# Second FFN product of token groups 1 to 7 as seven half-size products, with the FFN inputs kept in DRAM

### What is the reference?

```python
# per core: x [4096, 1024]; LN_EPS = 1e-5
def _L0_attn_ref(x, Wqkv, bqkv, Wout, bout):
    qkv = einsum('btd,de->bte', x, Wqkv) + bqkv
    q, k, v = split(qkv, 3, axis=-1)
    q = q / norm(q); k = k / norm(k)
    kv = sum(k * v, axis=-2, keepdims=True)
    return einsum('btd,de->bte', q * kv, Wout) + bout

def _L0_ffn_ref(x, ln1_g, ln1_b, w1, b1, ln2_g, ln2_b, w2, b2):   # hidden size 4096
    h = layer_norm(x, ln1_g, ln1_b)
    h = einsum('bsd,hd->bsh', h, ternary_quant(w1)) + b1
    h = gelu(h)
    h = layer_norm(h, ln2_g, ln2_b)
    return einsum('bsh,dh->bsd', h, ternary_quant(w2)) + b2

x = x + _L0_attn_ref(_layernorm(x), ...)
x = x + _L0_ffn_ref(_layernorm(x), ...)
```

### What does the change do?

In groups 1 to 7 the second product is split in 2 x 2 x 2 halves (tokens, hidden features, output features) and computed as seven products of half size in Winograd's form of Strassen's scheme. Each is done in two parts of 128 tokens, 16 matmuls each. The four combinations of the weight quarters (`t1` to `t4`, fp8) are made once on VectorE during group 0's tail, the four of `h4T` (`s1` to `s4`, bf16) on VectorE in each group after its last chunk. The sums of products are formed by leaving a PSUM bank accumulating, and `take` adds the bank to the residual after each of the 14 parts. The token statistics come after the third part and, on VectorE, after the four sums. To make room for `s1`, `s2` and `t1` to `t4` in SBUF, `z1T` of groups 2 to 7 is stored to DRAM after the second stage and loaded again, one group at a time, into two slots; `z1T` is laid out by group. Group 0 keeps the full product.

```diff
...
@@ -74,6 +75,13 @@
+    esZ = ExitStack()
+    esZ.enter_context(nc.sbuf_tensor("pad_zring", [128, 2 * 4096], BF16))
+    s12 = [esZ.enter_context(nc.sbuf_tensor(f"s{i + 1}", [128, 16 * 256], BF16))
+           for i in range(2)]
+    tw = [esZ.enter_context(nc.sbuf_tensor(f"t{i + 1}", [128, 16 * 512], FP8))
+          for i in range(4)]
+    esZ.close()
     z1T = sb("z1T", [128, 8 * T], BF16)
@@ -140,7 +148,7 @@
     sbC("pad_w1q2", [128, 8 * H], FP8)
-    sbC("pad_w2q", [128, 32 * D], FP8)
+    w2h = sbC("w2h", [128, 16 * D], BF16)
     h4T = sbC("h4T", [128, 32 * 512], BF16)
@@ -171,10 +179,12 @@
     y1p1 = p3.enter_context(nc.psum_tensor("y1p1", [128, 512], F32))
-    p3.enter_context(nc.psum_tensor("pad_z3", [128, 512], F32))
+    pe5 = p3.enter_context(nc.psum_tensor("pe5", [128, 512], F32))
     y2p = [p3.enter_context(nc.psum_tensor(f"y2p{i}", [128, D], F32)) for i in range(2)]
...
     y1p = [y1p0, y1p1]
+    bk = {"a": y2p[0][:, 0:512], "b": y2p[0][:, 512:1024], "c": y2p[1][:, 0:512],
+          "d": y2p[1][:, 512:1024], "e": pe5[:, :]}
...
@@ -269,6 +282,11 @@
+    def ready_order(g):
+        return [4 * g + i for i in ((0, 1, 2, 3) if g == 0 else (0, 2, 1, 3))]
+
+    W_READY = (10, 11, 13, 14)
+
     def qblock(s, e, i):
@@ -291,10 +309,33 @@
+    h4v = h4T[:, :].rearrange("p (m k) -> p m k", m=32)
+    w2v = w2q[:, :].rearrange("p (m e) -> p m e", m=32)
+    a11, a12 = h4v[:, 0:16, 0:256], h4v[:, 16:32, 0:256]
+    a21, a22 = h4v[:, 0:16, 256:512], h4v[:, 16:32, 256:512]
+    b11, b12 = w2v[:, 0:16, 0:512], w2v[:, 0:16, 512:1024]
+    b21, b22 = w2v[:, 16:32, 0:512], w2v[:, 16:32, 512:1024]
+    s1, s2 = (s[:, :].rearrange("p (m k) -> p m k", m=16) for s in s12)
+    s3 = a21
+    s4 = w2h[:, :].rearrange("p (m k) -> p m k", m=32)[:, 0:16, 256:512]
+    t1, t2, t3, t4 = (t[:, :].rearrange("p (m e) -> p m e", m=16) for t in tw)
+
     def kbuf(j):
...
-    z1T3 = z1T[:, :].rearrange("p (c t) -> p c t", c=8)
+    def zcol(g, c):
+        return z1T[:, g * 4096 + c * 512:g * 4096 + (c + 1) * 512]
+
+    def zblk(t, c):
+        o = (t // 4) * 4096 + c * 512 + (t % 4) * 128
+        return z1T[:, o:o + 128]
+
+    def ztile(t):
+        g3 = z1T[:, (t // 4) * 4096:(t // 4 + 1) * 4096].rearrange("p (c k) -> p c k", c=8)
+        return g3[:, :, (t % 4) * 128:(t % 4 + 1) * 128]
+
+    def zslot(g):
+        return z1T[:, (g % 2) * 4096:(g % 2 + 1) * 4096]
@@ -327,12 +368,25 @@
             b2l.inc(sy.dma_start(out=beta2b[:, :], in_=b2_d.broadcast_to([128, D])), 16)
-            for t in range(NT):
-                sy.wait_ge(od.h, t + 1)
-                ost[t % 4].inc(sy.dma_start(out=rows(out_d, t), in_=x2slot(t)), 16)
-                if t + 4 < NT:
-                    sy.wait_ge(ost[t % 4].h, 16 * (t // 4 + 1))
-                    x2l[t % 4].inc(sy.dma_start(out=x2slot(t), in_=rows(x2_d, t + 4)), 16)
+            sy.wait_ge(zev.h, NT)
+            for g in range(2, NG):
+                zsp.inc(sy.dma_start(out=z_d[g * 128:(g + 1) * 128, :],
+                                     in_=z1T[:, g * 4096:(g + 1) * 4096]), 16)
+            sy.wait_ge(zsp.h, 16 * (NG - 2))
+            for g in range(NG):
+                if g + 2 < NG:
+                    sy.wait_ge(y1d.h, 32 * (g + 1))
+                    zl[g % 2].inc(sy.dma_start(out=zslot(g),
+                                               in_=z_d[(g + 2) * 128:(g + 3) * 128, :]), 16)
+                for k, t in enumerate(ready_order(g)):
+                    if g == 0:
+                        sy.wait_ge(od.h, k + 1)
+                    else:
+                        sy.wait_ge(wev.h, 14 * (g - 1) + W_READY[k])
+                    ost[t % 4].inc(sy.dma_start(out=rows(out_d, t), in_=x2slot(t)), 16)
+                    if t + 4 < NT:
+                        sy.wait_ge(ost[t % 4].h, 16 * (t // 4 + 1))
+                        x2l[t % 4].inc(sy.dma_start(out=x2slot(t), in_=rows(x2_d, t + 4)), 16)
             for k in range(4):
...
@@ -779,8 +833,10 @@
                 k = 32 * g + m
-                if m == 0:
+                if m == 0 and g < 2:
                     te.wait_ge(zev.h, 4 * g + 4)
+                if m == 0 and g >= 2:
+                    te.wait_ge(zl[g % 2].h, 16 * (g // 2))
                 if k == 0:
@@ -790,25 +846,81 @@
                                    lhsT=w1q[:, c * H + m * 128:c * H + (m + 1) * 128],
-                                   rhs=z1T[:, c * T + g * 512:c * T + (g + 1) * 512],
+                                   rhs=zcol(g if g < 2 else g % 2, c),
                                    start=(c == 0), stop=(c == 7))
...
-            def y2_mm(g, i):
-                t = 4 * g + i
+            def y2_mm(t):
                 if t >= 2:
...
                 for m in range(32):
-                    if i == 0:
-                        te.wait_ge(h4d.h, 32 * g + m + 1)
+                    if t == 0:
+                        te.wait_ge(h4d.h, m + 1)
                     for hh in range(2):
                         mm = te.matmul(out=y2p[t % 2][:, hh * 512:(hh + 1) * 512],
-                                       lhsT=h4T[:, m * 512 + i * 128:m * 512 + (i + 1) * 128],
+                                       lhsT=h4T[:, m * 512 + t * 128:m * 512 + (t + 1) * 128],
                                        rhs=w2q[:, m * D + hh * 512:m * D + (hh + 1) * 512],
...
                 y2d.inc(mm)
+
+            def token_sums(g):
+                te.wait_ge(aqd.h, 32 * g + 32)
+                te.wait_ge(asd.h, 32 * g + 32)
+                for i in range(4):
+                    te.matmul(out=mis[:, 24 + i:25 + i],
+                              lhsT=accs[:, (g % 2) * 512 + i * 128:(g % 2) * 512 + (i + 1) * 128],
+                              rhs=onesf[:, 0:1], start=True, stop=True)
+                    mm = te.matmul(out=mis[:, 28 + i:29 + i],
+                                   lhsT=accq[:, (g % 2) * 512 + i * 128:(g % 2) * 512 + (i + 1) * 128],
+                                   rhs=onesf[:, 0:1], start=True, stop=True)
+                smm.inc(mm)
+
+            def product(bank, left, p, right, opens):
+                for m in range(16):
+                    mm = te.matmul(out=bk[bank], lhsT=left[:, m, p * 128:(p + 1) * 128],
+                                   rhs=right[:, m, :], start=(opens and m == 0), stop=(m == 15),
+                                   skip_group_check=not opens)
+                wpm.inc(mm)
+
+            def y2_winograd(g):
+                e0 = 14 * (g - 1)
+                if g == 1:
+                    te.wait_ge(od.h, 4)
+                    te.wait_ge(twd.h, 4)
+                else:
+                    te.wait_ge(wev.h, e0)
+                te.wait_ge(h4d.h, 32 * g + 16)
+                product("b", a11, 0, b11, True)
+                te.wait_ge(h4d.h, 32 * g + 32)
+                product("a", a12, 0, b21, True)
+                te.wait_ge(s1d.h, g)
+                product("c", s1, 0, t1, True)
+                token_sums(g)
+                product("d", a11, 1, b11, True)
+                product("e", a12, 1, b21, True)
+                te.wait_ge(s2d.h, g)
+                te.wait_ge(wev.h, e0 + 1)
+                product("b", s2, 0, t2, False)
+                te.wait_ge(wev.h, e0 + 2)
+                product("a", s1, 1, t1, True)
+                te.wait_ge(s3d.h, g)
+                te.wait_ge(wev.h, e0 + 6)
+                product("b", s3, 0, t3, False)
+                te.wait_ge(wev.h, e0 + 4)
+                product("d", s2, 1, t2, False)
+                te.wait_ge(s4d.h, g)
+                te.wait_ge(wev.h, e0 + 3)
+                product("c", s4, 0, b22, False)
+                te.wait_ge(wev.h, e0 + 8)
+                product("b", a22, 0, t4, False)
+                te.wait_ge(wev.h, e0 + 9)
+                product("d", s3, 1, t3, False)
+                te.wait_ge(wev.h, e0 + 7)
+                product("a", s4, 1, b22, False)
+                te.wait_ge(wev.h, e0 + 12)
+                product("d", a22, 1, t4, False)
@@ -825,19 +937,13 @@
                             bcm.inc(mm)
-                y2_mm(g, 0)
-                te.wait_ge(aqd.h, 32 * g + 32)
-                te.wait_ge(asd.h, 32 * g + 32)
-                for i in range(4):
-                    te.matmul(out=mis[:, 24 + i:25 + i],
-                              lhsT=accs[:, (g % 2) * 512 + i * 128:(g % 2) * 512 + (i + 1) * 128],
-                              rhs=onesf[:, 0:1], start=True, stop=True)
-                    mm = te.matmul(out=mis[:, 28 + i:29 + i],
-                                   lhsT=accq[:, (g % 2) * 512 + i * 128:(g % 2) * 512 + (i + 1) * 128],
-                                   rhs=onesf[:, 0:1], start=True, stop=True)
-                smm.inc(mm)
-                for i in range(1, 4):
-                    y2_mm(g, i)
+                if g == 0:
+                    y2_mm(0)
+                    token_sums(0)
+                    for t in range(1, 4):
+                        y2_mm(t)
```

(129 more changed lines are left out.)

### What did one profiled run look like?

One profiled execution on the slowest core, in us unless ns is written; L12 is line 12 of the kernel. 1 busy time (PEld: TensorE's weight loads), 2 busy tenths in 40 slices (PEclk: granted clock), 3 DMA queues, 4 the chain that ended last, 5 costly groups with the idle time before them and its releaser, 6 DMA issues.

```text
span 1502.2 us, 22587 instructions; the slowest of 8 cores (1494.4 to 1502.2 us)
## 1 busy us (share of the span) xinstructions
PE 1429.4 (95%) x6848; PEld 659.8 (44%) x6948; DVE 964.5 (64%) x1536; ACT 735.9 (49%) x1142; POOL 752.7 (50%) x453
## 2 busy tenths in 40 slices
PE   5899799989999898999999999999999999999998
PEld 2444344434444443444444444444444444444443
DVE  3677669838989886842942942952952952962961
ACT  2376668668777764621721731731731730730730
POOL 2234233356565553751961960960960970970870
PEclk9999899999999999999999999999999999999999
DMA  9599999547687752002002002002002002002001
GB/s 189 143 260 274 271 275 291 194 130 247 203 242 222 219 196 99 1 29 84 1 29 85 1 29 84 1 30 84 1 26 87 1 17 88 10 15 86 13 14 44
DMA packets 53121, 162.01 MB, mean 108 GB/s; under 512 B 6149, under 2 KB 6153, under 8 KB 53001
## 3 DMA queue, kind: packets, MB, share of 16 engines
q10 hardware_dynamic: 29810, 84.53, 18.6%
q1 hardware_dynamic: 18584, 67.65, 13.2%
q0 software_dynamic: 4608, 8.39, 3.6%
HBM read 135.37 MB, written 33.55 MB: 112 GB/s over the span
## 4 chain that ended last, share of the span: by engine, by line
PE 76%; DMA 10%; DVE 5%; DVEq 3%; issue 3%; ACT 2%; POOL 1%; ACTq 1%; POOLq 0%; SPq 0%
PE y1p L791 30%; PE y2p L807 29%; DMA wst<-w1t 6%; PE kvps L650 5%; PE patt L750 4%; PE q0ps L695 2%; PE q1ps L695 2%; DMA wkv<-wqkv 2%; DVE z1T L976 1%; DMA wst<-w2t 1%; DVEq L992 1%; DVEq L855 1%; DVE xr L988 1%; DMA xr<-x 1%; DVE stA L854 1%
## 5 line engine op out<-in xcount | busy, mean ns | idle before, releaser
L791 PE MATMUL y1p<-z1T,w1q 128*128 128x512 bf16 x2001 | 454.0, 381 | 9.0 <-ACT h4r L607 5.2
L417 POOL TENSOR_TENSOR accq<-accq,sqb 128x512 f32<-128x512 f32 x248 | 423.0, 1706 | 51.1 <-ACT sqb L595 18.1
L807 PE MATMUL y2p<-w2q,h4T 128*128 128x512 fp8e4 x2048 | 444.6, 379 | 0.0
L607 ACT ACTIVATE h4r<-y1p,cols_sb,mc 128x512 bf16<-128x512 f32 x256 | 197.0, 770 | 331.1 <-PE y1p L791 323.2
L1029 DVE TENSOR_SCALAR h4T<-h4r,cols_sb 128x512 bf16<-128x512 bf16 x256 | 297.8, 1163 | 51.2 <-ACT h4r L607 50.7
L791 PEld LDWEIGHTS y1p<-z1T,w1q 128*128 128x128 fp8e4 x2048 | 195.0, 98 | 267.8 <-issue 49.8
L807 PEld LDWEIGHTS y2p<-w2q,h4T 128*128 128x128 bf16 x2048 | 200.5, 98 | 239.7
L650 PE MATMUL kvps<-wkv,z1T 128*128 128x512 bf16 x999 | 231.1, 387 | 1.3 <-issue 0.2
L595 ACT ACTIVATE sqb<-h4r 128x512 f32<-128x512 bf16 x256 | 160.3, 626 | 89.1 <-POOL accq L417 88.7
L1049 DVE SCALAR_TENSOR_TENSOR x2r<-y2p,sB,x2r 128x1024 f32<-128x1024 f32 x32 | 41.1, 1284 | 233.9 <-PE y2p L807 233.3
L414 POOL COPY accq<-sqb 128x512 f32<-128x512 f32 x8 | 7.0, 877 | 347.6 <-ACT sqb L595 347.6
(11 more groups left out here) (102 smaller groups left out, 1138.6 us busy)
## 6 DMA issues: line engine op xcount, KB each, us to landing
xr<-x SPq DMA_DIRECT2D x64, 512.0 KB, 5.7
wst<-w1t ACTq DMA_DIRECT2D x52, 512.0 KB, 7.1
wst<-w2t ACTq DMA_DIRECT2D x32, 512.0 KB, 6.2
x2scr<-xr ACTq DMA_DIRECT2D x32, 512.0 KB, 4.0
wst<-w2t ACTq DMA_DIRECT2D x64, 256.0 KB, 4.2
x2r<-x2scr SPq DMA_DIRECT2D x32, 512.0 KB, 3.3
out<-x2r SPq DMA_DIRECT2D x32, 512.0 KB, 2.6
wst<-w1t ACTq DMA_DIRECT2D x24, 256.0 KB, 4.7
```

The source lines that it names most:

```text
L417: aqd.inc(gp.tensor_tensor(out=a, in0=a, in1=b, op=ALU.add))
L607: gld.inc(sc.activation(out=h4r[:, (m % 4) * 512:(m % 4 + 1) * 512], in_=y1p[m % 2][:, :], func=AF.Gelu, scale=mc[:, 0:1], bias=cols[:, C_ ...
L791: mm = te.matmul(out=y1p[m % 2][:, :], lhsT=w1q[:, c * H + m * 128:c * H + (m + 1) * 128], rhs=z1T[:, c * T + g * 512:c * T + (g + 1) * 51 ...
L807: mm = te.matmul(out=y2p[t % 2][:, hh * 512:(hh + 1) * 512], lhsT=h4T[:, m * 512 + i * 128:m * 512 + (i + 1) * 128], rhs=w2q[:, m * D + hh ...
```

### What were the times without the change?

| | |
|---|---|
| time, median of 3 runs | 1503.96 us (1501.13, 1503.96, 1519.87) |
| profiled execution, slowest core | span 1502.2 us |
| spans of the 8 cores | 1494.4 to 1502.2 us |
| TensorE matmul busy | 1429.4 us (95%) |
| VectorE busy | 964.5 us (64%) |
| ScalarE busy | 735.9 us (49%) |
| GpSimd busy | 752.7 us (50%) |
| chain that ended last, TensorE's share | 76%, of it y1p 30%, y2p 29% of the span |
| DMA | 162.01 MB, mean 108 GB/s |

### Faster or slower?

The edit cost 3.1% of the run time.

The changed kernel takes 1550.74 us (median of 4 runs) beside 1502.97 us for the kernel before (median of 4 runs): ratio 1.0309, 95% interval 1.0285 to 1.0333, slower by 3.1%. One run in each of these sets, 1575.44 and 1519.87 us, fell into a slower state of the chip, and the ratio is taken from the other, fast runs alone. Spans of the eight cores in the profiled run are 1538.8 to 1550.4 us, and the mean granted TensorE clock is 0.964 and 0.965 on the two dies where it was 0.987 and 0.986.

A forecast was written before the change was run, and what follows sets the result against it. TensorE was taken to bound the kernel. Per group, 6.9 us saved against 9 stall plus 2 smaller waits gave 30 us more, plus some 5 in group 0; sums back to back gave even; between them 1522 us, range 1466 to 1546.

The forecast's parts named there:

- The matmuls saved: Second FFN product on TensorE: each of seven groups falls from 256 to 224 matmuls, 6.9 us less, 48.6 us in all.
- The wait of 9 us: TensorE's stall for the first take if VectorE and GpSimd alternate: take near 29 us after the turn, wanted at 20.
- The price of a sum: One VectorE sum of 128x4096 bf16: between 1.7 and 4.3 us by rows, taken at 2.2.
- Group 0's extra: Some 5 us more in group 0 for the weight differences.
- turn by turn: VectorE and GpSimd alternate after the turn: 9 us stall plus 2 against 6.9 saved, 4 us more a group, 30 in all.
- sums back to back: VectorE's four sums run without alternating with GpSimd: stall nearer 6 us a group, and the change is even.
- small waits: TensorE's smaller waits, besides the 9 us stall for the first take: 2 us.
- The way to a faster kernel: Sums don't meet GpSimd, take there at 20 us, about 1 us stall a group: 43 us off, 1461; over 2% faster 0.16.

### Why was the prediction right and where it was wrong?

The measured time is 1550.7 us, the forecast was 1522 with a range up to 1546. The direction was right; of the 47.8 us that the kernel lost, the forecast had 18. The likeliest outcome in the forecast was a time within 2% of the kernel before.

**The main cause.** In seven groups TensorE stands still for 9 us because four sums on VectorE and four residual additions on GpSimd come at the same moment and hold each other up, one operation at a time. With the additions left out the kernel took 1484.3 us beside 1504.5 for the kernel before, with the sums left out 1482.8 us, with both there 3.1% more than before. In the profile a sum of 4096 bf16 columns takes 2.28 us with no full addition beside it and 4.25 to 4.43 us with one, and an operation on four numbers a partition takes 0.16 us alone and 2.2 us.

**What held.** The matmuls saved, 6.9 us a group: the mean record of a matmul stayed at 379 ns wherever it didn't follow the wait, and with either load taken away the group was 3.6 us shorter than before (110.08 against 113.68 us). The forecast that the first addition of a product to the residual, `take`, would come near 29 us after the start of the group's second product, if VectorE and GpSimd take turns: it began at 28.8 and ended at 29.5. The wait of 9 us, measured at 8.7 to 9.0. The price of a sum, taken at 2.2 us: 2.28. The Trainium skill, "VectorE: DVE Perf Modes", mode 2x_1P, was cited for two elements a cycle on 16-bit tensors; the 2.28 us for 4096 columns, 0.56 ns a column, agree: adding a PSUM tile to the residual takes 0.75 us for 512 f32 columns and 1.28 for 1024, so 1.04 ns for each further column. Group 0's extra: 5 us forecast, 6.3 measured, a wait of 4.67 and 1.7 of slow clock.

**The step that failed.** The prediction worked out two ways, turn by turn (30 us more, and 5 in group 0, so 1539) and sums back to back (even), and then set its number between them, at 1522. None of the rows that it read pointed to the second way; they showed an operation of VectorE's with two inputs in SBUF ending just as GpSimd's did. The second way was also summed too low: a stall of 6 us with the same 2 us of small waits and 5 us in group 0 is 13 us more, not even. The way to a faster kernel, 6.9 less about 1 us a group, is 41 us and not 43, and its 1461 lay outside the range, which began at 1466. Taking turns held in full: in the profile the ends of sums and adds alternate, about 2.2 us apart. The Trainium skill, "SBUF — State Buffer", section "Who interferes with whom", says that a VectorE instruction with two SBUF inputs contends with a GpSimd instruction that reads SBUF; the 0.16 us that became 2.2 agree.

**The missing term.** The turn-by-turn sum had the idle time but put what it does to TensorE's clock at nothing. After 8.7 to 9.0 us of standing still the granted clock was 0.53 over the next 4.6 us, and 32 matmuls took 9.2 us instead of 7.07. That is 2.2 us in each of seven groups, 15 us in all. With 36 matmuls more a group to fill the wait, the clock stayed at 1.00 and the kernel, for all its added work, fell from a ratio of 1.0309 to 1.0247, 9.4 us by the length of its groups; the rest was taken back by another wait that the slow clock had hidden.

**The small waits.** They were put at 2 us a group and measured 1.2 (0.9 for the last chunk, 0.3 for the first sum); that error went the other way, by 6 us. Of the 46.6 us that the groups took more, 35 were in the turn-by-turn sum. The slow clock's 15 less these 6, about 3 that no term names, and small differences in the other terms make up the rest. Above 1546, the top of the range, the time came by the clock: with the wait filled by spare matmuls, and so no slow clock behind it, the kernel took 1542.9 us, inside the range.

**What the order of VectorE's program cost.** Two of the four sums are needed only by the eighth and tenth part, but stood ahead of the first take, for which the sixth part waits. With just these two moved behind it, and all work kept, the kernel took 1513.5 us, ratio 1.0063: 37 us of the loss were this order. Its groups take 114.01 us where they took 113.68: two delays of 2.5 to 2.9 us (in some groups part of the second passes at the slow clock) and the 1.2 us of small waits eat up the 6.9 us saved, and group 0's extra time comes on top.

What stays open: half a microsecond a group that no term names, and whether the additions, moved rather than left out, would have made the kernel faster than before; no kernel with them moved was run.

### What carries over to other kernels?

When a change takes work from the engine that bounds the kernel and gives some to another, lay out that other engine's order at the moment where the first will wait, and price each operation beside what its neighbour does then: here 2.3 us of VectorE's became 4.4, and two loads that each alone left TensorE waiting for 0.7 to 1.5 us made it wait for 9 together. Put ahead of the result that is waited for only what it needs. Where a stall of TensorE as long as this is forecast, add to it the matmuls at half clock that follow, and look whether a later wait takes part of them back.

### What did the runs show of the hardware?

- Two engines with long operations queued took turns one operation at a time, the ends about 2.2 us apart, and the time of being held up is recorded as busy: GpSimd's adds went from 73.9 to 125.4 us without any more work in them, and an operation of 0.16 us was recorded at 2.2.
- After 8.7 to 9.0 us of idle TensorE the next matmuls came 427 ns apart instead of 216, in each of the seven groups. After waits of 2.5 us, in the kernel with two sums moved, the clock fell in four groups of seven on core 5 (0.63 to 0.68 over the next 4.6 us) and stayed at 1.00 in three, and on the eight cores together it fell in 29 of 56; after waits of 0.7 to 1.5 us, with the sums or the additions left out, it never fell. The Trainium skill, "TensorE: Matmul & The Clock Gate", section "What's actually happening", has just two levels, 1.2 and 2.4 GHz; these spacings agree.
- A slow clock can hide another wait: with the wait of 9 us filled, 0.67 us of waiting for the sixth take came up, so 2.2 us of dip were worth 1.34. With two sums moved a dip of 1.68 us shortened the next wait by 1.68 and was worth nothing.
- The differences of 8192 fp8 columns took 8.7 us each, 1.06 ns a column, where bf16 took 0.56. No fp8 gain showed on VectorE.
